# Local attention and feed-forward: the loop over five layers written out on all engines

**Trace summary.** The page is one execution under the profiler, slowest core; times in us unless marked ns, Lnnn a source line. Parts: engine busy times, 40 slices in busy tenths (PEclk is TensorE's granted clock), DMA queues, the critical chain, the costliest instruction groups (busy, mean ns, idle before and its releaser), DMA issues. The chain is left out here.

```text
span 5784.0 us, 168469 instructions
## 1 busy us (share of the span) xinstructions
PE 4596.7 (79%) x67664; PEld 2807.2 (49%) x67664; DVE 4146.2 (72%) x6571; ACT 4223.9 (73%) x8543; POOL 2649.3 (46%) x1155
## 2 busy tenths in 40 slices
PE   1000699999999999876666699999999999959888
PEld 0000366666666666532222266666666666625554
DVE  6889677777777777665656577777777777756766
ACT  4664477777777777648888677777777777738878
POOL 0000466565566656414344566566656666501430
PEclk6555899999999999976666799999999999979999
DMA  1000222222222222200000122222222222200000
GB/s 54 1 1 0 66 56 71 60 66 62 68 60 71 62 63 64 49 14 1 0 1 1 36 58 67 63 66 64 68 64 67 62 67 64 57 10 1 4 3 8
DMA packets 181369, 248.64 MB, mean 43 GB/s; under 512 B 52076, under 2 KB 80232, under 8 KB 180072
## 3 DMA queue, kind: packets, MB, share of 16 engines
q1 hardware_dynamic: 176264, 221.95, 15.4%
q10 hardware_dynamic: 4320, 15.73, 0.9%
HBM read 43.50 MB, written 5.24 MB: 8 GB/s over the span
## 5 line engine op out<-in xcount | busy, mean ns | idle before, releaser
L402 PE MATMUL PS<-arena 128*128 128x512 f32 x2304 | 1210.3, 622 | 57.4 <-DVE arena L1018 24.1
L1094 POOL TENSOR_TENSOR lns<-arena 128x1024 f32<-128x1024 f32 x192 | 547.1, 2849 | 887.6 <-DVE arena L980 709.7
L1094 POOL TENSOR_TENSOR arena<-arena 128x1024 f32<-128x1024 f32 x192 | 621.4, 3236 | 477.2 <-DVE arena L980 477.2
L969 DVE TENSOR_REDUCE arena<-arena 128x32 f32<-128x2048 f32 x192 | 438.9, 2286 | 474.4 <-ACT arena L769 472.2
L1097 POOL TENSOR_TENSOR lnc<-arena 128x1024 f32<-128x1024 f32 x192 | 546.0, 2844 | 0.0
L464 PEld LDWEIGHTS PS<-arena 64*64 64x64 f32 x24576 | 397.8, 136 | 245.4 <-issue 242.4
L2489 POOL TENSOR_TENSOR arena<-arena 128x1024 f32<-128x1024 f32 x128 | 297.1, 2360 | 467.6 <-ACT arena L2320 467.6
L402 PEld LDWEIGHTS PS<-arena 128*128 128x128 f32 x2304 | 370.6, 192 | 284.5 <-issue 115.9
L768 ACT ACTIVATE arena<-PS 128x512 f32<-128x512 f32 x768 | 475.1, 619 | 24.9 <-PE PS L402 13.0
L1097 POOL TENSOR_TENSOR arena<-arena 128x1024 f32<-128x1024 f32 x192 | 483.7, 2519 | 0.0
L769 ACT ACTIVATE arena<-PS 128x512 f32<-128x512 f32 x768 | 479.0, 624 | 0.0
(11 more groups left out here) (277 smaller groups left out, 10793.5 us busy)
## 6 DMA issues: line engine op xcount, KB each, us to landing
arena<-arena SPq DMA_DIRECT2D x2880, 64.0 KB, 2.0
arena<-in_L_ffn_Wqkv ACTq DMA_DIRECT2D x30, 512.0 KB, 4.2
arena<-in_L_ffn_Wo SPq DMA_DIRECT2D x48, 128.0 KB
scratch<-arena SPq DMA_DIRECT2D x4, 1024.0 KB, 4.6
arena<-scratch SPq DMA_DIRECT2D x4, 1024.0 KB, 7.9
arena<-in_L_ffn_W SPq DMA_DIRECT2D x12, 341.0 KB, 2.9
arena<-in_L_ffn_Wqkv SPq DMA_DIRECT2D x6, 512.0 KB, 4.5
arena<-in_ffn_scales SPq DMA_DIRECT2D x12, 128.0 KB, 2.9
```

The source lines that it names most:

```text
L402: pe.matmul(PS[:, QKV + bank, :], xs[uu % 2][:, par * P:(par + 1) * P], w, start=True, stop=True).then_inc(qkv_ready, 1)
L969: dve.tensor_reduce(nrm[:, 3, :], h3(sq), AX_X, ALU.add).then_inc(norm2_own, 1)
L1094: pool.tensor_tensor(halves(heads(t2)), halves(heads(raws[par]))[:, :, ::-1, :], sine, ALU.mult)\
```

**Old kernel.**

| what | value |
|---|---|
| time, median of 3 runs | 5786.21 us (5779.51 to 5790.05) |
| profiled execution | 5785.77 us, span 5784.0 us |
| busy: PE, VectorE, ScalarE, GpSimd | 4596.7, 4146.2, 4223.9, 2649.3 us |
| granted TensorE clock, mean | 0.886 |
| instructions | 168469 |
| instruction queue q8 | 552 packets, 9.04 MB |
| instruction queue q14 | 233 packets, 1.91 MB |

**Computes.**

```python
# B, T, DIM = 8, 256, 128; DEPTH = 6; HEADS = 16; DIM_HEAD = 64; WINDOW = 32; DIM_INNER = 341
def attn_layer(x, Wqkv, qs, ksc, Wo):
    q, k, v = split(x @ Wqkv)                  # 3 x 16 heads x 64
    q, k = l2norm(q) * qs, l2norm(k) * ksc
    q, k = rotary(q, scale), rotary(k, 1 / scale)
    # each window of 32 looks at itself and at the window before it
    sim = einsum('bhwie,bhwje->bhwij', q, look(k)) * 8.0
    attn = softmax(where(mask, -max, sim))
    return einsum('bhwij,bhwje->bhwie', attn, look(v)) @ Wo

def ffn_layer(x, g, bln, W1, b1, W2, b2):
    a, gate = split((layernorm(x) * g + bln) @ W1 + b1)
    return a * gelu(gate) @ W2 + b2

for i in range(DEPTH):
    x = attn_layer(shift_tokens(x), ...) + x
    x = ffn_layer(shift_tokens(x), ...) + x

# the chain (each with a layer norm in front):
# attn_a0, this stack, attn_b0, this stack again, attn_a1, mix, attn_b1, mix
```

**Patch.** On every engine the loop instruction over `DEPTH - 1` layers becomes a Python loop, so that its 20 bodies per call are written out one after the other, with each count and address a constant. The bodies themselves, their order and their waits stay as they are. (`nth(turn, per_turn, j)` is `turn * per_turn + j + 1`; `wait_alone` puts a count that is no integer into a register first.)

```diff
@@ fa_tensor
-            with pe.Fori(0, DEPTH - 1) as l:
+            for l in range(0, DEPTH - 1):
                 for b in range(1, BODIES):
                     body(first + l, b, True, False)
                 body(first + l + 1, 0, True, False)
@@ fa_scalar
-            with act.Fori(0, DEPTH - 1) as l:
+            for l in range(0, DEPTH - 1):
                 for b in range(1, BODIES):
                     body(l, b, True, False)
                 body(l + 1, 0, True, False)
@@ fa_vector
-            with dve.Fori(0, DEPTH - 1) as l:
+            for l in range(0, DEPTH - 1):
                 for b in range(1, BODIES):
                     body(first + l, b, True, False)
                 body(first + l + 1, 0, True, False)
@@ fa_gpsimd
-            with pool.Fori(0, DEPTH - 1) as l:
+            for l in range(0, DEPTH - 1):
                 for b in range(BODIES):
                     body(first + l, b, False)
@@ ffn_sync
-            with sp.Fori(0, DEPTH - 1) as l:
+            for l in range(0, DEPTH - 1):
                 g = (first + l) * BODIES
                 for tt in range(TILES):
                     windows(g + 2, tt, False)
```

**Effect.** The edit saved 1.0% of the run time.

The kernel with the loop written out took 5720.34 us (median of 4 runs) against 5782.86 us, a ratio of 0.9896 with a 95% interval of 0.9883 to 0.9910: 60 us faster by the ratio. The range ahead ended at 5735 us, and the gain is nearly twice the 32 us forecast.

The account below looks back on a forecast made before the run. TensorE was taken to set the pace of the attention and feed-forward stage, busy about 70 of any 75 us. 5786 less 32 us for eight jumps gave 5754, stated as 5755 us, between 5735 and 5780.

Parts of the forecast that it names:

- The failed step: Body of the loop that loads new weights: keeps its 1.94 us idle spell without a named cause, may shift it; counted nothing.
- The jump: Four backward jumps per engine in each of two calls: 3.96 us saved per jump, eight jumps give 32 us.
- The excess of the next body: Body behind a jump: takes 74.29 us against 72.80 in straight code, 1.49 us of the 3.96 us per jump.
- Waits against the counter cost nothing by themselves: Wait values computed from the loop counter: other loop bodies follow in about 73 us, so nothing was counted for removing them.
- More code costs no more to fetch: Instruction queues: a loop of this length is taken to be fetched anew at each turn already, so longer code costs nothing.
- The rival on the slower side: Straight code on five engines fetched late: 1.94 us in each of 40 bodies, 78 us, giving 5832 us; slower had 0.07.

**Why the forecast was right in sign and wrong in size.**

**The main cause.** A body here is the work on four tiles of 128 tokens, 72.8 us long when nothing holds it up; the loop's turn holds four. 36 of the 60 us come from TensorE's stream alone: with its loop alone written out the kernel had a ratio of 0.9938 (0.9921 to 0.9954), that is 0.0062 x 5783 us. What it removed is mostly late instructions. In the loop some bodies kept TensorE idle for up to 3.8 us without any engine to wait for, worst in the five bodies of the first call that load weights (76.0 to 80.0 us, 24.5 us more in all than after). They are late because of where the blocks of the stream begin in them, not because of the loop as such: 50 idle instructions ahead of the loop moved the spell to the body before and won 17 us (ratio 0.9971), 112 ahead of the straight code brought spells back and cost 29 us (0.9946 against 0.9896). The change made a body some 2555 instructions instead of some 2610 and so laid 32 of 44 bodies where nothing is late. That was not its purpose, and another length of code ahead gave less: this part of the gain is luck.

That the instructions were late can be read from their transfers. TensorE's come by the queue q8, 8.59 MB in 524 packets or 16.4 KB each, ten to a body. Ahead of one spell of the kernel before, the stretch from 1200.5 to 1201.5 us has one packet of q8:

```profile
q8 instruction: 1, 0.02, 6.0%
```

It lands at 1201.49 us, and TensorE goes on at 1202.87 us, after 1.94 us of idle time. In all eight traces the two calls have 154 spells of at least 0.7 us in these bodies, and 151 of them end 1.2 to 1.8 us after a packet of q8 has landed. Of the 492 idle times of that length for which another engine is named, 60 do, not far from what ten packets in 73 us make by chance.

The Trainium skill (Runtime: NRT & Kernel Launch, section Instruction fetch mechanics) says that a stream is refilled in 16 KiB blocks of 256 instructions, and that the cost of crossing a border is mostly hidden. The packets agree (ten a body of 2554). Most bodies of the kernel after agree with "mostly hidden" too; it does not hold for TensorE in the bodies of the kernel before with 3.2 to 3.8 us of spells, which took 76 to 80 us.

**The failed step.** The forecast set the body that loads weights apart, said that it "keeps its idle spell" of 1.94 us "without a named cause", and put it into the sum at nothing. That term measured 24.5 us, some 9 us of them by the granted clock (last section): the spells went. The trace of before already showed that they are not the load's: in the second call the bodies that load weights took 72.7 us, and other bodies had the spells. The forecast did read such a spell as a late fetch, but only as a danger to the straight code.

**The jump.** It was priced at 2.47 us for the body across it and 1.49 us for the next, 32 us for eight. The bodies across a jump gave 24.3 us (3.0 each), the next ones 3.6 us in all. The mechanism was right for the first: with ScalarE's loop alone put back into straight code those bodies take 75.2 to 75.4 us again, 19 us in all, ScalarE idle 2.2 to 2.7 us for its own instructions; with TensorE's loop alone back they take 73.4 and 74.6 us. The excess of the next body was not the jump's: with all loops kept and 50 idle instructions ahead that body took 72.8 us in the first call (73.9 before), so it was a late spell as well. That the term came near its sum, 28 us, is in part luck.

In the run with ScalarE's loop alone back, a packet of the other instruction queue, q14, lands 1.1 to 1.3 us before the end of each of these eight idle times. The same section of the Trainium skill says that a taken branch to a target outside the window that is held has to fetch it before execution goes on. The trace agrees for ScalarE: 2.3 to 3.4 us idle at each jump of the kernel before.

**Waits against the counter cost nothing by themselves.** This held. Bodies in the loop without a spell took 72.6 to 72.9 us, straight ones 72.7 to 72.8 us. But their instructions lengthen the body, and so move the borders.

**More code costs no more to fetch.** This held too. The instruction queues of one body across a jump before, and of the same body after:

```profile
q8 instruction: 12, 0.20, 1.1%
q14 instruction: 7, 0.06, 0.3%
```

```profile
q8 instruction: 10, 0.16, 1.0%
```

The jump costs two packets of TensorE's stream more, and the loop of four bodies is fetched anew in each turn. The rival on the slower side, late fetches in each of 40 bodies of straight code, does exist, but in a few bodies: the kernel after still has 1 to 2 us in some early bodies of each call (74.76 us, 75.01 us).

**Left open.** Counted in TensorE's instructions from the start of the program to the same matmul of each body, modulo 256, bodies at 40 to 95 and at 152 to 215 are held up and the others hardly (medians 1.1 and 1.6 us over 72.75 us, against 0.0). Why these was not settled; most spells lie among the short matmuls of L435 and L464, 64 to a group in some 0.8 to 1.1 us, or just behind, but no run changed these. Written out alone, TensorE gave 36 us; its loop put back alone cost 43 us and ScalarE's 31 us, more than the 60 us together, with intervals of some 10 to 13 us to each side; in the traces the two loops put back lengthen the 44 bodies by 37 and 19 us, which is the 55 us between before and after. About 12 us of the 67 between the two profiled spans lie outside the 44 bodies, at the ends of the calls and behind them, and were not followed.

**What to carry to other kernels.**

An idle spell of TensorE with no named cause is a term of its own: find all bodies that have it, in every call, before putting it down to whatever else such a body does, and look for a packet of the instruction queue that lands just ahead of its end. When an engine runs long stretches of short instructions, an edit that only lengthens or shortens its stream can move the time through where its blocks begin (0.3 to 0.5% here), so a gain of that size is tested by adding a few idle instructions ahead. Write a loop out first on the engine whose jump others wait for and on the one that sets the pace; here ScalarE and TensorE hold all that was found.

**What the runs showed of the hardware.**

24 or 50 instructions that wait for nothing, put ahead of the first call on TensorE alone, changed the kernel by +16 and -17 us (ratios 1.0028 and 0.9971).

A spell can also grow: two bodies of the loop before had the same 3.4 us of spells, and took 76.05 and 79.85 us. The windows of both bodies, and of the 12 us behind the spell in the second; after the engines' busy times come the granted clock, the transfers' share and GB/s:

```profile
893.00:970.00 77.00, 71.71 (x1267) 47.04 (x1266) 56.44 (x52) 58.35 (x109) 48.07 (x21) 1.00 0.29 75
...
1192.00:1272.00 80.00, 75.05 (x1263) 49.51 (x1262) 54.91 (x51) 57.66 (x107) 47.26 (x21) 0.94 0.27 71
...
1203.00:1215.00 12.00, 12.00 (x156) 7.54 (x152) 9.11 (x10) 5.76 (x11) 5.39 (x2) 0.57 0.25 73
```

In the second, TensorE had been idle for 1.94 us up to 1202.87 us, and the granted clock then fell to a mean of 0.57 for 12 us, 10.24 us of them at the lower level of 1.2 GHz; in the first it had been idle for 1.90 us up to 904.36 us, and the clock stayed at 1.00. The second body is 3.8 us longer, as much again as the spell. Of the five bodies that load weights in the first call, the other one near 80 us (79.98) has the same fall, the one of 77.89 us a shorter one, and the one of 76.26 us none. By the differences to the two without a fall, an estimate of 9 of the 24.5 us is the clock's. None of the 44 bodies of the kernel after has one.
